# Windows of eight scatters instead of four, and one product of 1024 edges read by ScalarE and then VectorE

**Trace summary.** One profiled execution on the slowest core, in us unless ns is written; L12 is line 12 of the kernel. 1 busy time (PEld: TensorE's weight loads), 2 busy tenths in 40 slices (PEclk: granted clock), 3 DMA queues, 4 the chain that ended last, 5 costly groups with the idle time before them and its releaser, 6 DMA issues. The chain is left out here.

```text
span 8660.4 us, 807149 instructions
## 1 busy us (share of the span) xinstructions
PE 7119.6 (82%) x366104; PEld 5809.4 (67%) x366104; DVE 3790.7 (44%) x20691; ACT 3075.5 (36%) x17349; POOL 1450.0 (17%) x1003
## 2 busy tenths in 40 slices
PE   3333329988999999999999999999999997048588
PEld 1000004446888889999999999999999996037466
DVE  3444410014444444444444444444444444769622
ACT  1223311112333334444444444444444442348322
POOL 1666650000466640000000000000000001000100
PEclk7555559999999999999999999999999998579699
DMA  5111137753211110000000000000000001575310
GB/s 219 5 3 5 5 64 272 265 205 142 72 0 0 0 0 0 0 0 0 0 0 0 0 0 0 0 0 0 0 0 0 0 0 57 211 128 161 92 50 21
DMA packets 266369, 428.76 MB, mean 50 GB/s; under 512 B 157208, under 2 KB 217072, under 8 KB 243076
## 3 DMA queue, kind: packets, MB, share of 16 engines
q1 hardware_dynamic: 126372, 304.92, 11.3%
q0 software_dynamic: 126768, 75.13, 6.2%
q10 hardware_dynamic: 13184, 48.21, 1.4%
HBM read 320.58 MB, written 107.57 MB: 49 GB/s over the span
## 5 line engine op out<-in xcount | busy, mean ns | idle before, releaser
L1072 PE MATMUL sc_HI<-sc_H,sc_V 128*32 128x24 f32 x100096 | 1945.8, 190 | 12.9 <-issue 4.6
L1072 PE MATMUL sc_LO<-sc_H,sc_V 128*32 128x24 f32 x100096 | 1946.3, 194 | 9.2 <-DVE sc_H L1037 5.9
L1072 PEld LDWEIGHTS sc_LO<-sc_H,sc_V 128*32 128x32 f32 x100096 | 1532.6, 109 | 456.5 <-DVE sc_H L1037 269.6
L1098 PE MATMUL sc_junk<-sc_warm 128*32 128x128 bf16 x20332 | 1656.5, 220 | 0.0
L1072 PE MATMUL sc_OG<-sc_H,sc_V 128*32 128x24 f32 x100096 | 1578.3, 193 | 8.1 <-issue 3.6
L1072 PEld LDWEIGHTS sc_HI<-sc_H,sc_V 128*32 128x32 f32 x100096 | 1537.9, 110 | 40.2 <-issue 15.2
L999 ACT ACTIVATE sc_AB<-sc_LO 128x2 f32<-128x2 f32 x3128 | 538.2, 172 | 2696.6 <-PE sc_LO L1072 2694.2
L1072 PEld LDWEIGHTS sc_OG<-sc_H,sc_V 128*32 128x32 f32 x100096 | 1301.2, 108 | 16.5 <-issue 15.1
L1031 DVE TENSOR_TENSOR_SCAN sc_C<-sc_AB 128x2 f32<-128x2 f32 x3128 | 505.6, 162 | 1780.1 <-ACT sc_AB L999 1780.1
L1098 PEld LDWEIGHTS sc_junk<-sc_warm 128*32 128x32 bf16 x20332 | 1241.3, 96 | 0.0
L1037 DVE SCALAR_TENSOR_TENSOR sc_H<-sc_O,sc_Tc 128x1 f32<-128x1 f32 x3128 | 497.9, 159 | 702.5 <-ACT sc_Tc L1005 702.5
(11 more groups left out here) (225 smaller groups left out, 9013.8 us busy)
## 6 DMA issues: line engine op xcount, KB each, us to landing
gc_cnt<-s_count SPq DMA_DIRECT2D x100, 1600.0 KB, 6.7
s_count<-n_zeros ACTq DMA_DIRECT2D x25, 1600.0 KB, 37.6
s_countT<-sc_zeros POOLq DMA_DIRECT2D x25, 1600.0 KB
mx_cnt<-s_count SPq DMA_DIRECT2D x25, 1600.0 KB, 6.7
ga_ct<-s_countT SPq DMA_DIRECT2D x125, 320.0 KB, 3.0
ga_wh<-s_wh SPq DMA_DIRECT2D x125, 128.0 KB, 2.8
n_x<-s_x SPq DMA_DIRECT2D x75, 128.0 KB, 2.1
ga_srow<-s_q SPq DMA_DIRECT2D x1, 6400.0 KB, 23.0
```

The costliest lines, as they stand in the source:

```text
L1072: last = nc.tensor.matmul(bank[32 * q:32 * q + 32, b // STEPS, col:col + W], V[:, k, c:c + 32], H[:, (b - 1) % SLOTS, k:k + 1].to_broadcas ...
L1098: nc.tensor.matmul(junk[0:32, 0:FW], warm[:, 0:32], warm[:, 0:FW], start=True, stop=True)
```

**Starting point.**

| what | value |
|---|---|
| time, median of three runs | 8656.09 us |
| profiled execution, its own time | 8662.01 us |
| its span in the profile | 8660.4 us |
| GpSimd scatters of the edges phase (L190), 392 | busy 702.0 us, idle before them 373.7 us |
| of that idle time, ended by a landed DMA | 175.2 us, 78 times |
| VectorE compare of one block with 512 edges (L254), 392 | mean 699 ns, and 141 ns to read its accumulator |
| ScalarE count of one block among 512 edges (L210), 392 | mean 662 ns, and 193 ns to read its accumulator |
| TensorE product of one block with 512 edges (L299), 784 | mean 583 and 627 ns |
| VectorE wait for GpSimd before L273, 14 groups | 417.6 us |
| GpSimd fill of `later`, 128 x 2048 (L178) | 1.79 us |
| GpSimd scatters of the scan phase (L1120), 392 | busy 609.5 us, idle before them 299.4 us |

**Computes.**

```
src = randint(0, 3125, (50000,)); dst = randint(...); sort both by dst
x = x + gnn(layernorm(x), edges)      # deg[dst] += 1; segment_sum over the edges, four times
x = x + recurrence(layernorm(x))
x = x + attention(layernorm(x), edges)  # segment_max, segment_sum over the edges
x = x + experts(layernorm(x))
```

**Modification.** A window is eight blocks, so 1024 edges, and a group is 56 blocks, so there are 7 groups instead of 14. TensorE writes one product of 1024 columns for each block, in two instructions, into a ring of three tiles; before it wrote the same 512 columns twice, one copy for each reader, in two tiles per reader. ScalarE reads the tile first and puts its result elsewhere; VectorE reads the same tile when ScalarE's count has arrived, and TensorE waits for VectorE alone. The scan phase scatters its transpose in windows of eight as well.

```diff
@@ -31,7 +31,7 @@
 BANK = 512
 COLS = [(c, min(BANK, N - c)) for c in range(0, N, BANK)]
 EDGES = 50000
-WIN = 4
+WIN = 8
 EG = 7 * WIN
 ENG = -(-EDGES // (P * EG))
 EB = ENG * EG
@@ -43,7 +43,7 @@
 CELLS = N * N
 BIG = 1e30
 EPS = 1e-5
-assert TILES % RING == 0 and N < 1 << BITS and T_PAD <= N and WIN * P == BANK
+assert TILES % RING == 0 and N < 1 << BITS and T_PAD <= N and WIN * P == 2 * BANK
 
 
 class Chain:
@@ -123,6 +123,7 @@
 
 
     BW = WIN * P
+    DOTS = 3
     with Phase(nc, "ed") as ph:
         src_i, dst_i = ph.sb("src_i", [P, EB], I32), ph.sb("dst_i", [P, EB], I32)
         src_f, dst_f = ph.sb("src_f", [P, EB]), ph.sb("dst_f", [P, EB])
@@ -140,7 +141,7 @@
         oh_lo, oh_hi = ph.sb("oh_lo", [P, EG, P], BF16), ph.sb("oh_hi", [P, EG, TILES], BF16)
         zb = ph.sb("zb", [P, P], BF16)
         half, deg, dinv = ph.sb("half", [P, TILES]), ph.sb("deg", [P, TILES]), ph.sb("dinv", [P, TILES])
-        hist, dot_a, dot_v = ph.ps("hist", [P, BANK]), ph.ps("dot_a", [P, 2, BW]), ph.ps("dot_v", [P, 2, BW])
+        hist, dot, equal = ph.ps("hist", [P, BANK]), ph.ps("dot", [P, DOTS, BW]), ph.sb("equal", [P, DOTS, BW], BF16)
         cols_in, rows_in, rows_free, bits_in = ph.sem("cols_in"), ph.sem("rows_in"), ph.sem("rows_free"), ph.sem("bits_in")
         consts, idx_ready = ph.sem("consts"), ph.sem("idx_ready")
         scattered, own, hot_ready, hot_used = ph.sem("scattered"), ph.sem("own"), ph.sem("hot_ready"), ph.sem("hot_used")
@@ -207,7 +208,7 @@
                         act.wait_ge(val_ready, g + 1)
                     act.wait_ge(dots_ready, g * EG + b + 1)
 
-                    nc.scalar.activation(dot_a[:, b % 2, :], dot_a[:, b % 2, :], ACT.Relu, bias=bias[:, :], scale=2.0,
+                    nc.scalar.activation(equal[:, b % DOTS, :], dot[:, b % DOTS, :], ACT.Relu, bias=bias[:, :], scale=2.0,
                                          accum_out=count_g[:, b:b + 1]).then_inc(counted, 1)
 
         K = 9
@@ -249,12 +250,12 @@
                                         hi[:, at].unsqueeze(2).to_broadcast([P, EG, TILES]), ALU.is_equal).then_inc(hot_ready, 1)
                 for b in range(EG):
 
-                    dve.wait_ge(dots_ready, g * EG + b + 1)
+                    dve.wait_ge(counted, g * EG + b + 1)
                     dve.sem_inc(started, 1)
                     nc.vector.tensor_tensor_reduce(
-                        out=dot_v[:, b % 2, :], in0=dot_v[:, b % 2, :], in1=later[:, b % WIN, :], scale=1.0, scalar=-BIG,
+                        out=dot[:, b % DOTS, :], in0=dot[:, b % DOTS, :], in1=later[:, b % WIN, :], scale=1.0, scalar=-BIG,
                         op0=ALU.add, op1=ALU.max, accum_out=best[:, b:b + 1]).then_inc(compared, 1)
-                dve.wait_ge(compared, g * EG + EG + 2)
+                dve.wait_ge(compared, g * EG + EG + 1)
                 ch(nc.vector.tensor_single_scalar(dup[:, :], best[:, :], 5.75, ALU.is_ge))
                 ch.wait()
                 ch(nc.vector.scalar_tensor_tensor(dkey[:, :], keyT[:, at], -1.0, spare[:, :], ALU.mult, ALU.add))
@@ -266,7 +267,7 @@
                 ch(nc.vector.scalar_tensor_tensor(dkey[:, :], key[:, at], -1.0, spare[:, :], ALU.mult, ALU.add))
                 ch.wait()
                 ch(nc.vector.tensor_tensor(dkey[:, :], dkey[:, :], dup[:, :], ALU.mult))
-                dve.wait_ge(counted, g * EG + EG + 2)
+                dve.wait_ge(counted, g * EG + EG)
                 ch(nc.vector.tensor_scalar_mul(cnt[:, at], count_g[:, :], 1.0))
 
                 dve.wait_ge(added, g * (EG // WIN) + 1)
@@ -284,8 +285,7 @@
         @block.tensor
         def _(pe):
             pe.wait_ge(zb_ready, 1)
-            pe.sem_inc(counted, 2)
-            pe.sem_inc(compared, 2)
+            pe.sem_inc(compared, 1)
             nc.tensor.matmul(hist[:, 0:P], zb[:, :], zb[:, :], start=True, stop=False, skip_group_check=True)
             with pe.Fori(0, ENG) as g:
                 pe.wait_ge(code_ready, g + 1)
@@ -293,11 +293,13 @@
                     n = g * EG + b
                     w = b // WIN * BW
 
-                    pe.wait_ge(counted, n + 1)
-                    pe.wait_ge(compared, n + 1)
-                    for dot in (dot_a, dot_v):
-                        last = nc.tensor.matmul(dot[:, b % 2, :], code[:, b * P:(b + 1) * P], code[:, w:w + BW],
-                                                start=True, stop=True)
+                    if b >= DOTS:
+                        pe.wait_ge(compared, n - DOTS + 2)
+                    elif b == 0:
+                        pe.wait_ge(compared, n + 1)
+                    for half in range(0, BW, BANK):
+                        last = nc.tensor.matmul(dot[:, b % DOTS, half:half + BANK], code[:, b * P:(b + 1) * P],
+                                                code[:, w + half:w + half + BANK], start=True, stop=True)
                     last.then_inc(dots_ready, 1)
                 pe.wait_ge(hot_ready, g * 2 + 2)
                 for j in range(EG):
```

**Predicted.** The prediction took GpSimd's stream of 392 scatters to bound the edges phase. Its terms, 101 - 10 - 71, made about 20 us less: 8636 us, range 8612 to 8656.

**Effect.** New time over old: 0.9956, so close to no change.

The changed kernel takes 8617.08 us (median of six executions, 8613.18 to 8618.97) against 8655.43 us of the kernel before, executed six times beside it (8651.25 to 8659.44). The ratio is 0.9956 with a 95% interval of 0.9943 to 0.9969: 38 us faster, a little under half a per cent. So differences of a few microseconds between these two traces are not read as the change's.

What follows compares the result with a forecast made beforehand.

Steps and rivals of the forecast that it cites:

- Three terms of the sum: Edges phase: 101 us less from waits, 10 us more from held-up scatters, 71 us more before the first scatter.
- the 49 waits that go: Edges phase, GpSimd: of 98 waits for a landing 49 remain; 42 x 1.97 + 7 x 2.6 = 101 us less.
- The hold-up of scatters under VectorE's preparation: Edges phase, group starts: two scatters held up, 17.8 us six times, 107 for 97, so 10 us more.
- The cost of the first group: Edges phase, nothing hides the first group: first scatter moves from 200.79 to about 272 us, 71 us later.
- Constants and preparation: Edges phase, before the first scatter: VectorE waits 11 us for the `later` constants; its preparation takes 10.4 us more.
- The compares: Edges phase, first group, VectorE: about 1.39 us per block, 56 blocks in 78 us, 49 more.
- strongest way to slower: Edges phase, first group: serial reading of one tile costs 2.1 us per block, 40 us more, time 8676 us.
- The step that failed: Scan phase: its scatters lie beside the longer recurrence, so nothing was counted for them.
- the forecast's terms made 91: Edges phase, GpSimd's stream of scatters: 101 us less for waits, 10 us more for hold-up; the stream saves 91 us.

**Why the prediction was right or wrong.**

The forecast was about 20 us faster, 8636 us, with a range of 8612 to 8656; measured were 38 us and 8617 us. The side and the range hold; the size is nearly half short. Three terms of the sum were off the same way, and one of them was put at nothing for a reason that failed.

The main cause of the measured gain is that GpSimd waits half as often in the edges phase. There it issues 392 scatters one behind the other, and before the change VectorE, which prepares them, stood waiting for it for 417.6 us. A scatter starts 0.30 us behind the end of the last, but about 2.25 us behind it where the landing of a window is awaited. The forecast put the 49 waits that go at 101 us. With a wait after every four scatters put back in that phase alone the changed kernel took 8712.56 us, 95.5 us more than without: about 1.95 us for each wait. That step was right to within 6 us. In these traces the wait is as long behind eight transfers as behind four, 2.2 us. The Trainium skill's page "DMA: Bandwidth & Descriptors", section "Anatomy of one DMA — SWDGE (gpsimd) path", puts a fixed cost of about 2 us on a DMA that GpSimd issues, mostly the receipt of its last write. The wait measured here comes near that figure; from issue to landing the profile gives a scatter of the edges phase 3.0 us in the median, which is more.

The hold-up of scatters under VectorE's preparation was right in kind and too large in size. The forecast said that only two scatters per group would fall under operations of twice the width, and that this would cost 10 us more than before. The two took 11.4 and 8.5 us instead of 1.55 each, so 16.8 us were lost where the forecast had 17.8, and in one of the six groups only the first was held up so long. The scatters' busy time, 702.0 us before and 702.6 us after, shows that with half as many groups the change cost less than 1 us here. The Trainium skill's page "SBUF — State Buffer", section "SBUF: two separate sides", says that VectorE and GpSimd share a port pair, and that a VectorE operation in a two-port mode, or one with two inputs in SBUF against a GpSimd operation that reads SBUF, holds the pair for the whole instruction. The trace agrees: the first scatter of a group began under the first of two wide operations that follow one another, which has two inputs, and ended 0.13 us behind the second.

The cost of the first group was mis-sized. The forecast had the first scatter 71 us later; it came 62.5 us later, at 263.25 us. Constants and preparation came near the forecast, 10.2 us for 11 and 10.1 us for 10.4, and the handover to GpSimd grew by 0.2 us. The compares grew by 42.1 us instead of 49, since a block took 1.27 us and not 1.39. A compare of 1024 elements took the 1.23 us of the forecast, but the 0.14 us in which the accumulator is read, which the forecast had added, runs beside the next compare: of three compares two start 1.19 us behind the last, and the third 1.43 us. The forecast's strongest way to slower, that the serial reading by ScalarE and then VectorE would cost 2.1 us per block, did not come true; VectorE was busy for 68.4 of the 71.0 us in which the first group was compared, so with three tiles it sets the pace.

The step that failed is the one that counted nothing for the scan phase, because its scatters lie beside a recurrence that takes far longer. They are off the chain that ends last, but they slow it. While they run a step of the recurrence takes 1.84 us, and 1.625 us behind them. With the scatters of that phase left out the kernel took 8512.31 us, 104.8 us less. The stretch of scatters shrank from 937.6 to 837.2 us with the change. With a wait after every four scatters put back in the scan phase alone the kernel took 8629.45 us, 12.4 us more than the changed one. In the traces of the kernels before and after the change the recurrence differs by 7.6 us. Its length moves by itself, though: it was 5193.3 us in the changed kernel and 5198.4 us in the kernel with the waits of the edges phase put back, which has the same scan phase. So some 8 to 12 us of the 38 come from there; the runs do not fix it closer.

Term by term the traces show a stream of edge scatters 95.4 us shorter where the forecast's terms made 91, a start 62.5 us later where it had 71, and a recurrence 7.6 us shorter where it had nothing. That makes 40.5 us, against the forecast's 20 and the 38.35 between the medians.

The steps of the recurrence show what the scan phase's gain depends on. Steps in which GpSimd starts no scatter take 1.62 us, also in its pauses until a landing; steps in which it starts one take 1.86 to 1.87 us; and those in which it starts the first one behind a pause take 1.96 to 2.04 us in the mean. So it is the scatter that costs, not the time for which the stream is open, and a pause that goes makes the scatter behind it cheaper. Open is by which path a scatter slows TensorE, and why one behind a pause costs more. ScalarE waits longer for TensorE's product, 1.02 us a step instead of 0.82 us without scatters, at a granted clock of 1.00 (2.4 GHz) in both.

**What to carry to other kernels.**

Where one engine issues many small transfers and waits for each batch, the price of a wait is the idle time until the landing less the gap between two issues, here 2.25 less 0.30 us. The wait was as long behind eight transfers as behind four, so the number of waits counted here and not the batch. Against that stands what a larger batch makes larger ahead of the first transfer: here 62 of 95 us went back into a first group that nothing hides. And work beside a long serial chain is not free merely because it ends before the chain does: compare the chain's pace while that work runs with its pace afterwards.

**What the runs showed of the hardware.**

Scatters of 128 values each, issued by GpSimd to device memory, made a recurrence of small instructions on TensorE, ScalarE and VectorE 13% slower (1.84 against 1.625 us a step), at 0 GB/s in the profile's rows, a DMA share of 0.17 to 0.19 and a granted clock of 1.00. Steps in GpSimd's pauses, while transfers were still landing, ran at 1.62 us. The Trainium skill's page "SBUF — State Buffer", section "SBUF: two separate sides", says that a DMA cannot slow a computation and that TensorE's port waits on nobody; whatever the path, the kernel without these scatters shows that they cost this one 104.8 us.
